# Tile scans a turn ahead, weighing in halves out of PSUM, and a one-hot comparison out of PSUM in a four-layer graph network

**Trace summary.** The page is one execution under the profiler, slowest core; times in us unless marked ns, Lnnn a source line. Parts: engine busy times, 40 slices in busy tenths (PEclk is TensorE's granted clock), DMA queues, the critical chain, the costliest instruction groups (busy, mean ns, idle before and its releaser), DMA issues. The chain is left out here.

```text
span 6587.9 us, 87214 instructions
## 1 busy us (share of the span) xinstructions
PE 4196.0 (64%) x15493; PEld 2858.5 (43%) x15494; DVE 3412.3 (52%) x8848; ACT 1754.0 (27%) x5140; POOL 3452.4 (52%) x3433
## 2 busy tenths in 40 slices
PE   7688888888889645555555656655555455445453
PEld 4466555555564433343444544434333332222222
DVE  6465666566571455555555645444444634333345
ACT  1333333333353500000000545444444310000000
POOL 0355555555510166666665255555555266666674
PEclk9766666666689766666666766666777766666666
DMA  2222222222220133333332223322222133333233
GB/s 81 59 71 72 73 68 73 72 70 73 73 56 4 41 101 95 90 94 92 94 95 70 69 77 81 80 76 80 77 74 74 49 93 87 92 88 88 85 92 93
DMA packets 330296, 505.58 MB, mean 77 GB/s; under 512 B 82093, under 2 KB 235770, under 8 KB 330234
## 3 DMA queue, kind: packets, MB, share of 16 engines
q0 software_dynamic: 146432, 386.15, 21.7%
q1 hardware_dynamic: 183802, 118.79, 6.5%
HBM read 475.29 MB, written 29.36 MB: 77 GB/s over the span
## 5 line engine op out<-in xcount | busy, mean ns | idle before, releaser
L656 POOL DMA_INDIRECT e_rows<-table,e_stage x3328 | 3389.6, 1018 | 2294.3 <-issue 1099.2
L686 PE MATMUL banks<-e_rows,e_hot 128*128 128x273 f32 (+2 forms) x4992 | 1778.8, 495 | 1158.2 <-issue 643.0
L693 DVE TENSOR_TENSOR acc<-acc,banks 128x273 f32 (+3 forms) x3328 | 1303.0, 392 | 1859.1 <-PE banks L686 705.6
L686 PEld LDWEIGHTS banks<-e_rows,e_hot 128*128 128x128 f32 x4992 | 1088.3, 260 | 1674.5 <-issue 855.7
L686 PE MATMUL banks<-e_rows,e_weighted_hot 128*128 128x257 f32 x1664 | 647.7, 534 | 28.3 <-issue 18.3
L770 ACT ACTIVATE e_apart<-const,dst_loc 128x128 f32<-128x128 f32 x1664 | 507.5, 388 | 0.1
L686 PEld LDWEIGHTS banks<-e_rows,e_weighted_hot 128*128 128x128 f32 x1664 | 393.4, 262 | 135.9 <-issue 66.8
L667 ACT COPY e_stage<-src_idx 128x8 int32 (+1 forms) x416 | 80.8, 197 | 1191.9 <-DMA e_rows<-table,e_stage 1153.4
L1196 ACT COPY e_scaledT<-banks 99x384 f32<-99x384 f32 x104 | 49.7, 478 | 1263.2 <-PE banks L1232 833.7
L875 PE MATMUL banks<-reach,const 64*128 (+1 forms) x416 | 102.2, 322 | 372.7 <-issue 234.6
L476 POOL MEMSET acc<- 128x13377 f32 x3 | 33.7, 11247 | 519.7 <-POOLq L140 438.3
(11 more groups left out here) (218 smaller groups left out, 5021.4 us busy)
## 6 DMA issues: line engine op xcount, KB each, us to landing
e_edge_in<-in_edge_attr SPq DMA_DIRECT2D x832, 80.0 KB
e_rows<-table,e_stage POOLq DMA_INDIRECT x3328
table<-n_row SPq DMA_DIRECT2D x49, 132.0 KB, 1.7
table<-n_row SPq DMA_DIRECT2D x49, 129.0 KB, 2.3
X<-in_x SPq DMA_DIRECT2D x1, 6272.0 KB, 23.4
values<-table SPq DMA_DIRECT2D x49, 128.0 KB, 2.1
table<-n_row SPq DMA_DIRECT2D x49, 128.0 KB, 1.7
out<-X SPq DMA_DIRECT2D x12, 512.0 KB
```

Of the source, the lines that this page charges most:

```text
L656: nc.gpsimd.indirect_dma_start(out=rows[:, u, q, 0:width], out_offset=None, in_=table, in_offset=bass.IndirectOffsetOnAxis(ap=stage[:, u, ...
L686: nc.tensor.matmul(banks[:, 2 + q % 4, 0:width], onehot, rows, start=True, stop=True).then_inc(summed_tile, 1)
L693: nc.vector.tensor_tensor(at, at, banks[:, 2 + q % 4, 0:width], ALU.add).then_inc(added, 1)
```

**Starting point.**

- median of three runs: 6621.8 us (6608.52 to 6625.67)
- profiled execution, its own time / span: 6589.74 us / 6587.9 us
- TensorE busy (matmul): 4196.0 us, 64%
- VectorE busy: 3412.3 us, 52%
- ScalarE busy: 1754.0 us, 27%
- GpSimd busy: 3452.4 us, 52%
- mean granted TensorE clock: 0.705

**Task.**

```python
# layer 0, 8 heads, with self loops
alpha = leaky_relu(s[src] + s[dst], 0.2)
m = segment_max(alpha, dst)
e = exp(alpha - m[dst])
a = e / segment_sum(e, dst)[dst]
attn = segment_sum(Vh[src] * a[:, :, None], dst)
# layer 1
agg = segment_sum(h[src] * W, dst)          # W: a filter for each edge
# layer 2, 1 head
a = leaky_relu(sum((h[src] + ee) * attn), 0.01)
a = exp(a - segment_max(a, dst)[dst])
out = relu(segment_sum(h[src] * (a / segment_sum(a, dst)[dst]), dst))
# layer 3
agg = segment_sum(xw[src] * norm[:, None], dst)
```

**Change tried.** In both softmax layers the first half of the chain of maxima (scan of each tile forward, back, and its ends) moves on the VectorE from the start of the turn that uses it to the end of the turn before, and the rest of the chain begins after the first addition. In layer 0 ScalarE writes the exponentials to PSUM as well, by one more activation, and the weighing reads them there in two halves, each with its own count for the TensorE. On the TensorE the values' transpose and the last sum now stand behind the delta and ahead of the turning of the one-hot tiles. In layer 3 the comparison reads the row of numbers from a copy in PSUM.

```diff
-                spread_psum = banks[:, 1, 0:NEIGHBOURS]
+                spread_psum = banks[:, 0, P:P + NEIGHBOURS]
...
-                                nc.scalar.activation(to, power[:, :, :].rearrange("p c (t h) -> p c t h", t=G), ACT.Exp).then_inc(exp_ready, 1)
+                                nc.scalar.activation(to, power[:, :, :].rearrange("p c (t h) -> p c t h", t=G), ACT.Exp)
+                                if later(n):
+                                    act.wait_ge(weighted, 2 * n)
+                                nc.scalar.activation(banks[:, 1, 0:GH], power[:, 0, :], ACT.Exp).then_inc(exp_ready, 1)
...
-                                if q == 0:
-                                    pe.wait_ge(weighted, j + 1)
+                                if q % (G // 2) == 0:
+                                    pe.wait_ge(weighted, 2 * j + q // (G // 2) + 1)
...
                             if inside(j + 1):
                                 spread_tops(j + 1)
+                            sums_of(j, u, 3)
                             if many and inside(j + 2):
                                 dst_side(j + 2)
-                            for q in range(3, 5):
-                                sums_of(j, u, q)
+                            sums_of(j, u, 4)
                             if inside(j + 1):
                                 turn_max(j + 1)
-                            for q in range(5, G):
+                            for q in range(5, G - 1):
                                 sums_of(j, u, q)
                             if inside(j + 1):
                                 delta(j + 1, un)
-                            if many and inside(j + 3):
-                                turn_hot(j + 3, (r + 3) % RING, 0)
                             if inside(j + 2):
                                 turn_val(j + 2)
+                            sums_of(j, u, G - 1)
                             if many and inside(j + 3):
-                                turn_hot(j + 3, (r + 3) % RING, 1)
+                                for g in range(G // 4):
+                                    turn_hot(j + 3, (r + 3) % RING, g)
...
-                        def weigh(n, u):
+                        def weigh(n, u, half):
 
                             dve.wait_ge(exp_ready, n + 1)
-                            to = rows[:, u, :, 0:D].rearrange("p t (h c) -> p t h c", h=HEADS)
-                            e = rows[:, u, :, D:ROW0].unsqueeze(3).broadcast_to([P, G, HEADS, HEAD_DIM])
-                            v.tensor_tensor(to, to, e, ALU.mult).then_inc(weighted, 1)
+                            to = rows[:, u, half * G // 2:(half + 1) * G // 2, 0:D].rearrange("p t (h c) -> p t h c", h=HEADS)
+                            e = banks[:, 1, half * GH // 2:(half + 1) * GH // 2].rearrange("p (t h) -> p t h", t=G // 2)
+                            v.tensor_tensor(to, to, e.unsqueeze(3).broadcast_to([P, G // 2, HEADS, HEAD_DIM]), ALU.mult).then_inc(weighted, 1)
...
+                        def tile_maxima(n, w):
+                            scan_tiles(n, w)
+                            scan_tiles_back(n, w)
+                            tile_tops(n)
+
+                        def all_maxima(n, w):
+                            carries(n)
+                            scan_on(n, w)
+                            scan_back(n, w)
+                            keep_top(n)
```

and in the edge loop without softmax:

```diff
+                        columns = iota_n if filtered else banks[:, 6, 0:P]
+                        if not filtered:
+                            v.tensor_copy(columns, iota_n).then_inc(columns_ready, 1)
+                            dve.wait_ge(columns_ready, 1)
...
-                            v.tensor_tensor(hot[:, u, :, :], iota_n.unsqueeze(1).broadcast_to([P, G, P]),
+                            v.tensor_tensor(hot[:, u, :, :], columns.unsqueeze(1).broadcast_to([P, G, P]),
```

More of the change, by code:

```diff
@@ L1070, in _ @@
                             keep_dst()
[L1071 to L1077, removed]
+                        tile_maxima(0, 0)
+                        all_maxima(0, 0)
                         if many:
@@ L1086, in _ @@
                             keep_dst()
-                            weigh(0, 0)
+                            weigh(0, 0, 0)
+                            weigh(0, 0, 1)
+                        tile_maxima(1, 1)
                         def batch(j, r):
-                            u, un, w = r, (r + 1) % RING, (r + 1) % 2
-                            more = inside(j + 1)
+                            u, un = r, (r + 1) % RING
+                            more, still = inside(j + 1), inside(j + 2)
                             blocks = load_blocks(DVE_ENGINE, j)
@@ L1097, in batch @@
                             rescale(j, blocks[0])
+                            add(0)
                             if more:
[L1099 to L1102, removed]
+                                all_maxima(j + 1, (r + 1) % 2)
                             add(1)
[L1104 to L1109, removed]
                             if many and more:
                                 logit(j + 1, un)
+                            add(2)
+                            if more:
+                                take_max(j + 1, un)
+                                if many:
+                                    leak(j + 1, un)
                             add(3)
                             if more:
-                                take_max(j + 1, un)
+                                powers(j + 1, un)
+                            if still:
+                                value(j + 2, (r + 2) % RING)
                             add(4)
+                            if many and still:
+                                keep_dst()
+                            add(5)
                             if many and more:
[L1117 to L1122, removed]
+                                weigh(j + 1, un, 0)
                             add(6)
-                            if many and inside(j + 2):
-                                keep_dst()
+                            if still:
+                                tile_maxima(j + 2, r % 2)
+                            if many and more:
+                                weigh(j + 1, un, 1)
                             add(7)
-                            if many and more:
-                                weigh(j + 1, un)
                         turns(nc, DVE_ENGINE, batch)
@@ L1150, in plain_edges @@
                 gathered = [sem(f"{tag}_gathered{u}") for u in range(RING)]
-                staged, hot_ready, summed_tile, added = (sem(f"{tag}_{n}") for n in ("staged", "hot_ready", "summed_tile", "added"))
+                staged, hot_ready, summed_tile, added, columns_ready = (sem(f"{tag}_{n}") for n in ("staged", "hot_ready", "summed_tile", "added", "columns_ready"))
                 if filtered:
```

**After the run.** Slower: a run takes 4.4% more time than it did.

The kernel became slower: 6903.56 us, median of 8 runs, against 6614.11 us before on the same chip, ratio 1.0444 (1.0422 to 1.0466). The profiled execution took 6895.74 us, its span is 6893.9 us.

| loop | before, us | after, us | |
|---|---|---|---|
| eight heads | 1,594 | 1,742 | +148 |
| filtered (not changed) | 1,307 | 1,308 | +1 |
| one head | 1,408 | 1,529 | +121 |
| plain | 1,224 | 1,257 | +33 |

What follows compares the result with a forecast made beforehand. The prediction took the TensorE as close to binding in the eight-head loop, with idle time to win. It summed 6621.8 - 115 (eight heads) - 70 (one head) - 0 (plain) = 6437, predicting 6440 us, range 6280 to 6600 us.

Steps and rivals of the forecast that it cites:

- its waits ahead of the delta and for the scale as gone: Eight-head loop, TensorE: waits of 101.1 and 41.8 us in some 92 turns vanish, 1.55 us a turn.
- The last sum behind the delta: Eight-head loop, TensorE: a sum and the values' transpose behind the delta help remove waits of 1.55 us a turn.
- half of the 134 us: One-head loop: tile tops come a turn ahead, ending TensorE waits of 134 us; half taken, 70 us won.
- "I take 0": Plain loop: gathers go on as before and a one-hot reading PSUM takes about as long, so 0 us won.
- The way to a slower kernel that was named: Eight-head loop: VectorE order holds back result banks, TensorE waits 2.15 us a turn, 224 us, giving 6661 us; slower: 0.12.
- The forecast of 185 us: Whole kernel: total won, 115 us in the eight-head loop and 70 us in the one-head loop.

**Why the prediction was wrong.**

It forecast 6440 us, 2.7% faster; the change made the kernel 4.4% slower. The main cause: the three loops that the change touches are not bound by the TensorE but tied to GpSimd's gathers. While gathers start one right behind another, 1.25 us apart, results of the TensorE reach their readers microseconds late, and late in a long row of gathers most of the VectorE's register instructions take 0.70 us instead of 0.04. In the eight-head loop the change put the last sum of a turn, which frees the row buffers for the next gathers, behind a chain that starts from such a late result (+148 us); in the other two it let the gathers run in longer rows without a break (one head +121, plain +33). A pause of about 1 us ahead of every fourth gather, on GpSimd alone, took the changed kernel from 6904 to 6417 us (one run).

Two things are left open. How late a result is does not by itself set the time. With the last sum put back in the changed kernel the signal of the destination scores, the result that the chain starts from, came 0.49 us after the matmuls' end instead of 3.97 (medians), as the matmuls ended later; the eight-head loop still took 1,661 us, against 1,594 before the change with 2.98. With the last sum put behind the delta in the kernel before, the signal was 1.17 us late, and the loop took 1,801 us: there the order cost without a later signal. And the TensorE's mean granted clock in the eight-head loop fell from 0.67 to 0.58 with the change, and it was busy 83 us longer with the same work; what share of the 148 us that makes was not tested.

- **The TensorE was taken as close to binding, and its waits ahead of the delta and for the scale as gone, 1.55 us a turn.** This step failed in kind. The scale's wait went, but the delta's grew from 1.1 to 2.7 us a turn. Busy 83% at a mean clock of 0.67 was read as near the limit; the TensorE's idle time was the tail of a ring: last sum, next gathers, late scores, maximum, exponent, delta, last sum. With seven of eight gathers left out the changed kernel's turn was 13.65 us instead of 16.87, the TensorE was busy 753 of 800 us, and no result came over 0.02 us late: there it does bind.
- **The last sum behind the delta** was taken as something to fill a wait with. But the last sum frees the row buffers of the next eight gathers, and behind the delta it waits for the late maximum, the exponent and the delta first. Put behind the delta and the values' transpose in the kernel before, with the turning of the one-hot tiles behind it and the VectorE's list as it was, it cost 207 us in the eight-head loop; put back in the changed kernel it returned 81. The two differ because in the kernel before the weighing stands behind the last addition, which is argued from the VectorE's waits and not tested. Putting the fourth addition, which empties the last sum's bank, ahead of the maximum's use again returned another 45. So 126 of 148 us came back with two places in the order; the other 22 are within what an unchanged loop varies.
- **One-head loop: half of the 134 us that the TensorE waited for the tile tops (the ends of the tiles' scans) was forecast as won.** The tops' wait did go, and the loop still lost 121 us. The last sum alone in the kernel before moved it to 1,420 us from 1,408, and the changed kernel with last sum and fourth addition put back stayed at 1,498: what is left is the tile scans and the rest of the maxima in their new places on the VectorE, and the spread tops in another PSUM bank; these two were not told apart. The loss comes by way of the gathers: 97% of them stand in rows of more than eight that start at most 1.45 us apart, instead of 48%. With the pauses the changed loop takes 1,262 us and the one before 1,303. So the idea was worth some 41 us (one trace of each), and only with the rows broken. How the VectorE's order lets the rows grow was not taken apart further.
- **Plain loop, "I take 0".** The comparison itself takes as long out of PSUM as said (1.22 us each way), but it no longer holds up GpSimd: the longest gather fell from 1.98 to 0.97 us (gathers of the plain loop, before and after).

  ```profile
  L656 POOL DMA_INDIRECT e_rows<-table,e_stage x832: 940/946/1981, 5296.4 to 6520.3; - x167
  ```

  ```profile
  L656 POOL DMA_INDIRECT e_rows<-table,e_stage x832: 943/949/969, 5565.8 to 6822.4; - x167
  ```

  The Trainium skill, "SBUF — State Buffer", section "Who interferes with whom", has it that a VectorE instruction with two SBUF inputs contends with a GpSimd instruction that reads SBUF. The trace agrees: the gather takes its row numbers from SBUF, and all 58 gathers over 1.2 us in the plain loop before overlap a comparison. With the gathers freed of it the loop became slower, 1,224 to 1,257 us, while the share of gathers in rows of more than eight grew from 69% to 87% (a gather that the comparison stretches ends a row); with the comparison back in SBUF it took 1,229. That the longer rows are the reason is argued from these shares, not tested alone. With the pauses the comparison from PSUM is the better one, 1,209 against 1,298 us.
- **The way to a slower kernel that was named** (tile scans and half a weighing between the last two additions starve the TensorE's banks in the eight-head loop, 6661 us) was not the one there: waits for a bank do not show among the TensorE's. In the one-head loop, for which it was not named, they do: 160.2 us of 800, against 2.9 before, and 64.4 of 1,100 with the pauses. How much of them is the new order and how much the slow register instructions was not tested. Its ground, that the VectorE runs in order and so a place in its list can cost, bore out for the fourth addition too.
- **What the new order is worth with the gathers' effect lessened.** With pauses in both, the kernels take 6417 us (changed, one run) and 6413 us, on different chips: the changed one gains 41 us in the one-head and 89 us in the plain loop and loses 171 us in the eight-head loop. The forecast of 185 us did not come there either. The effect is not gone with the pauses: in the eight-head loop the scores' signal is still 1.7 us late (median) in the changed kernel and 0.8 in the one before.

**What to carry to other kernels.**

An engine's idle time in a loop of several engines can be a symptom, as it was here: follow who releases whom once round the turn, and let what frees the buffers of the slowest supplier stand as early as it can. When a consumer waits with nothing shown, set its reader's start beside the producer's modelled end; a gap that ends with another engine's burst points to that burst, and a run without the burst tells. And freeing a supplier of a contention can cost time, as in the plain loop here: try a pause in it, which is cheap to write, before moving work around. The pause costs where the supplier is then the limit: the plain loop of the kernel before lost 74 us by it.

**What was not expected of the hardware.**

In the changed kernel eight gathers that start 1.25 us apart delay the signals of finished matmuls: 3.97 us (median) for the destination scores, 0.01 us with one gather in eight. The signal follows the gathers more than the matmuls: it came 2.6 us (median) after the turn's last gather had begun, 2.3 in the kernel before, and 2.8 with the last sum put back, though the matmuls ended 1.6 and 1.0 us ahead of that gather's start in the first two and 2.4 us behind it in the third. Late in rows of more than eight most of the VectorE's register instructions take 0.70 us in place of 0.04 (91% over 0.3 us in the one-head loop). The Trainium skill, "SBUF — State Buffer", section "Who interferes with whom", says of SBUF's ports that a DMA never contends with a compute engine and that the TensorE never waits on anyone. No run here shows whether the late signals have to do with those ports. What in the chip holds them (the writing of descriptors, the signals, the supply of instructions) was not tried. The mean DMA traffic does not explain it: the one-head loop with pauses moved 87 GB/s instead of 71 and had 1.6% slow register instructions instead of 12.8%.
